# Twenty more unread products on TensorE, and the gates loaded behind the first rows

## The diff under test

SyncE issues the two loads of the gates behind the rows of batch 0 and ahead of those of batches 1 to 3; it was behind all four. ScalarE waits for the gates, takes the tanh and loads the table for Gelu behind `centre(0)` and ahead of `scale_x(0)`; it was behind `centre(1)`. TensorE gets 4 more unread products ahead of `transpose_ctx(1)`, 6 ahead of `transpose_ctx(2)`, 6 ahead of `transpose_x(1)` and 4 ahead of `attention(1)`.

```diff
         def _(sp):
-            for b in range(B):
+            def load_rows(b):
                 sp.dma_start(x_sb[:, TB * b:TB * (b + 1), :], xt_d[:, TB * b:TB * (b + 1), :]).then_inc(x_in[b], 16)
+
+            load_rows(0)
             sp.dma_start(gates[:, 0:1], g_xattn.rearrange(flat, a=1).broadcast_to([P, 1])).then_inc(gates_in, 16)
             sp.dma_start(gates[:, 1:2], g_ffn.rearrange(flat, a=1).broadcast_to([P, 1])).then_inc(gates_in, 16)
+            for b in range(1, B):
+                load_rows(b)
             sp.dma_start(w1_raw[:, :, :], sw1_d).then_inc(w1_in, 16)
...
             centre(0)
-            scale_x(0)
-            centre(1)
             act.wait_ge(gates_in, 32)
             act.activation(tanh_g[:, :], gates[:, :], ACT.Tanh).then_inc(tanh_done, 1)
             act.activation(warm[:, :], gates[:, :], ACT.Gelu)
+            scale_x(0)
+            centre(1)
             scale_ctx(0)
...
             attention(0)
             stay_busy(6)
+            stay_busy(4)
             transpose_ctx(1)
             bias_columns()
+            stay_busy(6)
             transpose_ctx(2)
+            stay_busy(6)
             transpose_x(1)
             transpose_x2(0)
+            stay_busy(4)
             attention(1)
```

## The computation

```python
# x, ctx_2048: (4, 256, 256); E = 8 experts, K = 2, hidden 1024, RANK 32, cap = 160
xq = quant_dequant_act_1x128(layernorm(x))      # fp8 e4m3 rounding, scale per 128 values of a row
wq = quant_dequant_weight_128x128(ctx_2048)     # the same, scale per 128x128 block
x = x + tanh(g_xattn[0]) * einsum('emk,enk->emn', xq, wq)
...
# _moe_forward on layernorm(x)
probs = softmax(xt @ gate_w); top_p, top_i = top_k(probs, 2)
for k in range(K):                              # each token goes to two experts, up to cap each
    h = gelu(einsum('ecd,edf->ecf', buf, w1) + b1[:, None, :])
    y = einsum('ecf,efd->ecd', h, w2) + b2[:, None, :]
    y = y + einsum('ecr,erd->ecd', gelu(einsum('ecd,edr->ecr', buf, wd)), wu)
    out = out + tok * keep * w
out = out + 0.2 * (gelu(xt @ sw1 + sb1) @ sw2 + sb2 + gelu(xt @ swd) @ swu)   # shared expert
x = x + tanh(g_ffn[0]) * out
```

## Where the time went without the edit

| | before |
|---|---|
| time, median of 3 | 234.91 us (234.84 to 234.96) |
| profiled execution, its own time | 234.97 us |
| its span | 233.2 us |
| TensorE busy | 217.1 us, 93% |
| VectorE busy | 183.8 us, 79% |
| ScalarE busy | 146.7 us, 63% |
| GpSimd busy | 98.1 us, 42% |

### Its profile

The page is one execution under the profiler, slowest core; times in us unless marked ns, Lnnn a source line. Parts: engine busy times, 40 slices in busy tenths (PEclk is TensorE's granted clock), DMA queues, the critical chain, the costliest instruction groups (busy, mean ns, idle before and its releaser), DMA issues.

```text
span 233.2 us, 4413 instructions
## 1 busy us (share of the span) xinstructions
PE 217.1 (93%) x1642; PEld 207.8 (89%) x1642; DVE 183.8 (79%) x385; ACT 146.7 (63%) x297; POOL 98.1 (42%) x94
## 2 busy tenths in 40 slices
PE   4665968999998999999999999999999999999995
PEld 2454866999998999999999999999999999999995
DVE  2989998998969489779969996895895896993541
ACT  2599979852576585667457584675665865813460
POOL 3350602300058997223000888587360452546600
PEclk9997699999999999999999999999999999999999
DMA  7799101149322602921731947848557349665551
GB/s 215 249 232 238 49 0 45 48 157 318 113 79 75 233 3 74 353 93 56 238 124 41 352 82 184 290 48 216 213 59 256 108 55 306 110 179 60 55 184 45
DMA packets 26124, 34.02 MB, mean 146 GB/s; under 512 B 4492, under 2 KB 22854, under 8 KB 26056
## 3 DMA queue, kind: packets, MB, share of 16 engines
q1 hardware_dynamic: 20760, 27.20, 36.3%
q0 software_dynamic: 3968, 5.25, 13.7%
q10 hardware_dynamic: 1376, 1.31, 1.7%
HBM read 28.77 MB, written 6.55 MB: 151 GB/s over the span
## 4 chain that ended last, share of the span: by engine, by line
PE 75%; DVE 14%; DMA 3%; ACT 3%; issue 2%; SPq 1%; POOL 0%; DVEq 0%; ACTq 0%
PE ps L742 23%; PE ps L743 22%; PE ps L744 22%; DMA gates<-in_g_ffn_dram 3%; PE ps L939 2%; PE ps L954 2%; DVE w_lo L1218 2%; PE ps L899 1%; DVE power L1137 1%; DVE cq_t L1344 1%; DVE x_sb L1186 1%; ACT xg L524 1%; DVE x_max L1145 1%; SPq L326 1%; PE ps L814 1%
## 5 line engine op out<-in xcount | busy, mean ns | idle before, releaser
L460 ACT ACTIVATE gl<-ps,bias_t 128x320 f32<-128x320 f32 (+1 forms) x96 | 48.6, 511 | 47.1 <-PE ps L744 46.8
L717 POOL DMA_INDIRECT acc_rows<-y_sb,tok_idx x24 | 43.6, 1817 | 56.3 <-DVE y_sb L1296 42.0
L1254 DVE TENSOR_TENSOR h_lo<-gl,h_hi 128x640 fp32r<-128x640 f32 (+1 forms) x48 | 37.3, 780 | 6.9 <-ACT h_hi L445 5.7
L704 POOL DMA_INDIRECT xg<-x_rows,tok_idx x24 | 27.6, 1152 | 33.9 <-DVE tok_idx L1354 19.4
L742 PE MATMUL ps<-xgt_hi,w_hi 128*128 128x320 f32 x128 | 40.3, 315 | 0.7 <-DVE xgt_lo L1282 0.7
L743 PE MATMUL ps<-xgt_lo,w_hi 128*128 128x320 f32 x128 | 39.6, 309 | 0.0
L744 PE MATMUL ps<-xgt_hi,w_lo 128*128 128x320 f32 x128 | 39.6, 309 | 0.0
L1252 DVE CAST h_hi<-gl 128x640 fp32r<-128x640 f32 x32 | 16.4, 511 | 17.1 <-ACT gl L460 16.9
L1218 DVE TENSOR_TENSOR w_lo<-w_raw,w_hi 128x1024 fp32r<-128x1024 f32 x20 | 23.6, 1218 | 3.5 <-ACT w_hi L405 3.5
L742 PEld LDWEIGHTS ps<-xgt_hi,w_hi 128*128 128x128 f32 x128 | 24.1, 188 | 0.9 <-DVE xgt_lo L1282 0.9
L743 PEld LDWEIGHTS ps<-xgt_lo,w_hi 128*128 128x128 f32 x128 | 24.1, 188 | 0.0
(11 more groups left out here) (204 smaller groups left out, 614.1 us busy)
## 6 DMA issues: line engine op xcount, KB each, us to landing
w_raw<-in_L_ffn_w_dram SPq DMA_DIRECT2D x16, 1024.0 KB, 5.7
w_raw<-in_L_ffn_sw_dram SPq DMA_DIRECT2D x4, 1024.0 KB, 7.0
x_sb<-in_x_dram SPq DMA_DIRECT2D x4, 256.0 KB, 4.8
ctx_sb<-in_ctx_dram ACTq DMA_DIRECT2D x4, 256.0 KB, 5.3
x_rows<-x SPq DMA_DIRECT2D x4, 256.0 KB, 2.1
acc_rows<-x_sb SPq DMA_DIRECT2D x4, 256.0 KB
wu_raw<-in_L_ffn_wu_dram SPq DMA_DIRECT2D x3, 256.0 KB
out_dram<-acc_rows SPq DMA_DIRECT2D x1, 768.0 KB, 5.2
```

The lines of the kernel that those rows point to most:

```text
L460: act.activation(gl[par][:, f, 0:n], src[:, 0:n], ACT.Gelu, bias=bias_t[:, c:c + 1]).then_inc(gelu_done, 1)
L704: pool.indirect_dma_start(out=xg[0:n, (e % 2) * CH + c, :], out_offset=None, in_=x2_rows[:, :], in_offset=bass.IndirectOffsetOnAxis(ap=tok ...
L717: pool.indirect_dma_start(out=acc_rows[:, :], out_offset=bass.IndirectOffsetOnAxis(ap=tok_idx[0:n, col:col + 1], axis=0), in_=y_sb[0:n, e ...
L1254: dve.tensor_tensor(lo, src, hi.bitcast(f32), ALU.subtract).then_inc(h_split, 1)
```

## On the chip

New time over old: 1.0121, so slower.

The change makes the kernel slower: 237.93 us, median of 4 runs (236.89 to 238.31), against 234.94 us before (4 runs, 234.84 to 234.96). The ratio is 1.0121, with a 95% interval of 1.0089 to 1.0153. The profiled execution took 238.31 us, with a span of 236.6 us.

A forecast was written before the change was run, and what follows sets the result against it. The prediction took VectorE and ScalarE to bound the head, whose gains reach the end. 234.91 - 0.48 us for earlier gates, products free and a little from the clock, gave 234.4 us, between 233.6 and 235.3 us.

The forecast's parts named there:

- The gates "near 6 us": Start of the head: behind one batch of rows the gates should land near 6 us instead of at 11.12 us.
- the first scaling of x that "hardly moves": ScalarE in the head: tanh and table load fit its 1.75 us wait for the gain, so scale_x(0) hardly moves.
- The gates are on the path: In the head, bound by VectorE and ScalarE: the gates' load, 7.79 us long and landing at 11.12 us, is on that path.
- The 0.48 us at the rounding of the first context: VectorE in the head: first context scaled a good 1 us earlier, but only 0.48 us idle before its rounding to gain.
- The products cost nothing: TensorE in the head: twenty products take some 2.7 us, but a clock lifted from 0.53 lets the transposes take that back.
- the less likely case: Clock stays low, products take some 4 us, ScalarE held at x_out(1), about 235.6 us; chance 0.17 of over 0.2% slower.
- the clock gains little: TensorE in the head: a faster clock itself gains little, since TensorE held ScalarE up by only 0.16 us at 26.66.

## Afterwards

### Why the prediction was wrong

I forecast 234.4 us (0.5 us faster) and the kernel takes 237.93 us, 3.0 us slower, outside the range of 233.6 to 235.3 us.

- **Main cause: the loads of the gates, moved ahead of three of the four batches of rows, hold those rows up.** With nothing but this reordering the kernel took 237.11 us instead of 234.96, which is 2.15 of the 3.0 us. The profile of the change shows DMA at 136 and 35 GB/s from 4 to 6 us, where it had 381 and 357, and VectorE idle for 1.77 us until the second context lands and for 1.39 us until the rows of batch 1 land at 10.97 us. With two loads of one 512-byte piece each in that place, the gates left at the end, the kernel took 235.36 us; so two more loads cost 0.4 us by the medians, and the gates' 256 pieces of 4 bytes, spread over 128 partitions, 1.75 us more. I priced only what the early gates would bring, and put what they would push back at nothing, without a reason. The profile before already had the price: 85 and 22 GB/s from 8 to 10 us, when the gates and the very last of the context were on the way.
- The Trainium skill, "DMA: Bandwidth & Descriptors", section "Queues, rings and completion order", says that each DMA engine takes the descriptors of one queue in ring order; by that rule rows issued behind the gates wait for them. The trace agrees: from 4 to 6 us SyncE's queue moved 140 packets with next to no bytes (0.00 MB; 429 packets and 0.42 MB before), and the rows issued at 2.27 us landed 8.70 us later. The second context, which is issued from ScalarE's queue, was held up too, so the hole isn't confined to SyncE's queue.
- **The gates "near 6 us", and the first scaling of x that "hardly moves": missed.** I read the gates' 7.79 us from issue to landing as time spent behind the rows. Behind one batch of rows the second of them still took 7.0 us and landed at 8.78 us, and the table load behind them ended past 10 us, so ScalarE scaled the first batch at 10.41 instead of 8.13 us. That turned out not to be what set the time: with ScalarE's order left alone the kernel was as slow (237.11 against 237.38 us), since VectorE was waiting for rows anyway.
- **The gates are on the path: right for the kernel before.** With two small loads more ahead of them they landed 1.17 us later, and the shared expert started 1.18 us later.
- **The 0.48 us at the rounding of the first context: the idle time goes, but nothing gets shorter.** The wait is gone in the profile after, because VectorE is itself 2.2 us late and no longer ahead of ScalarE. Whether earlier gates would have won the 0.48 us with the rows on time stays open; no kernel had both.
- **"The products cost nothing": wrong, in two ways.** By themselves they took the kernel from 234.96 to 236.54 us. First, I had named it only as the less likely case that they run at the low clock and hold ScalarE up; in the profile of the products alone ten of them took 2.30 us, ScalarE waited 1.05 us, and the head (all that stands ahead of the shared expert) ended 0.79 us late. In the full change this did not happen: the low clock had come at 12 to 16 us, and TensorE had 1.00 from 20 us on, as it also had with the gates moved and no products. That the clock gains little was right: with 1.00 from 20 to 24 us the head, 2.2 us late at the rounding of the first context, was still 2.19 us late at the shared expert.
- **Second, a term I did not have at all: forty more instructions on TensorE.** Its instructions come in blocks of 16 KB by DMA, as the weights do. One such block now falls into the end of a 1 MB load of an expert's weights near 120 us: it runs from 120.48 to 121.46 us, and the last six packets of the load follow only from 121.45 us; before, it started with the last packet. Forty instructions put into idle time took the kernel from 235.02 to 235.88 us with the head untouched, and the transposes near 129 us 1.34 us late; the full change with twenty unread products removed at the start, so that the count is as before, took 237.01 us and lost nothing between the shared expert and the transposes near 130 us. This is about 0.9 us of the 3.0 (237.93 - 237.01, measured in different sets of runs), and 1.13 us in the profile.
- The Trainium skill, "Runtime: NRT & Kernel Launch", section "Instruction fetch mechanics", says that instructions are refilled in blocks of 16 KiB, 256 instructions, by a DMA queue of the sequencer, at a cost that is "mostly hidden". The page of the profile agrees on the size (13 packets, 0.21 MB, for 1,642 weight loads and 1,642 products, that is 253 a block), and the cost stays hidden in the kernel before. After the change it doesn't: the first reader of the load that a block falls into starts 1.4 us later than the head's delay explains.

### What to carry to other kernels

A small load is not a cheap one when it is cut into many pieces. Before a broadcast of a scalar to 128 partitions gets a better place, read from the profile what DMA moves while it passes, and weigh that against what the engines wait for: here the best of the places tried was behind all rows. Ask of a load that is moved forward which loads it moves back, and which engine waits for those. In a kernel whose weights land just in time, a few instructions more on one engine shift its instruction blocks against the loads; before an unread product is judged by its clock, compare the landing of the loads far behind it.

### What the runs showed of the hardware

- Two loads of 512 bytes each, in 256 pieces of 4 bytes to 128 partitions, took DMA from 381 to 136 GB/s and from 357 to 35 GB/s in two successive microseconds; with one piece each, to one partition, in that place it moved 365 and 340 GB/s.
- A block of 16 KB of instructions ahead of the last packets of a 1 MB load went with a first reader of that load 1.4 to 1.6 us later, behind four to six straggling packets (123.16 against 119.57 us, less 2.19 us of head; 121.17 against 119.57 us with the head unchanged). Where it started with the last packet it cost nothing.
- A full clock (1.00 instead of 0.53) between 20 and 24 us moved nothing forward where VectorE (3.83 of 4 us) and ScalarE (4.00 of 4 us) were busy nearly all the time.
- The spread of a kernel's times did not go with its loss: 234.64 to 235.85 us before, 235.20 to 237.66 us in the same set with forty instructions more, but 236.85 to 237.32 us with the gates' loads moved, which cost more. What makes it wider with the forty instructions wasn't tried.
